# First attention of a two-layer network on one Trainium2 core: four heads a step, value and output weights multiplied out per head

### What is the reference?

```python
q = (x @ wq).reshape(b, s, H, HD).transpose(0, 2, 1, 3)   # k and v alike
gk = (g_tok @ wk).reshape(b, -1, H, HD).transpose(0, 2, 1, 3)   # gv alike
att = jnp.einsum('bhwqd,bhwkd->bhwqk', qw, kw) * SCALE    # windows of 128
att = jnp.where(cm, neg, att)                             # causal in the window
p = jax.nn.softmax(att, axis=-1)
local_out = jnp.einsum('bhwqk,bhwkd->bhwqd', p, vw).reshape(b, H, s, HD)
gp = jax.nn.softmax(jnp.einsum('bhsd,bhgd->bhsg', q, gk) * SCALE, axis=-1)
global_out = jnp.einsum('bhsg,bhgd->bhsd', gp, gv)
out = (local_out + global_out).transpose(0, 2, 1, 3).reshape(b, s, H * HD)
return out @ wo
```

### What was edited?

**Weights.** All four weight matrices are loaded whole (512 KB each) in `setup_block`, in the order wv, wo, wq, wk, and stay. In the first `ln_block`, PE turns wv (8 transposes) after the steps that keep its clock, ACT copies the result, and between the second and third chunk of its own transposes PE makes, for each of the 16 heads, the product of the head's value weight and output weight (128 x 128, contraction over 64). DVE copies these into `vo`. Several patterns and zero fills of `setup_block` go.

**Steps.** A step is four heads on one tile: 64 steps (QUADS x NT). Per step PE makes two masks of 320 columns with a full 128-row identity, then four score products, five transposes instead of three per pair, and five products (four heads, one for the globals of all four) that accumulate straight into the output bank. The values are replaced by `u`, the product of a tile of rows with four heads' `vo` (one product of 512 columns per step). The product with wo, its copy on ACT, and the zero padding of the values go. In steps 4 to 51 PE also projects one q or k chunk of the next four heads per step; `u` and q or k share bank J_B in turn. DVE's order is now: inverses of i-1, maxima of i, copy of the transposes of i-2, copy of `u`. ACT copies both q and k, after its exponentials. POOL also spreads the globals' keys.

**Ahead of the loop** PE projects 16 chunks of q and k, the keys of the globals for all heads, four tiles of `u`, and the globals' `u` (16 products of 32 rows of output). The other 12 tiles of the first `u` are made in steps 0 to 3.

```diff
             for step in range(2, 3 * HALF, 2):
                 pe.wait_ge(variance_steps, step)
                 keep_clock()
+            if first:
+                turn_values()
             for _ in range(FILLERS):
                 keep_clock()
             for c in range(NC):
 
+                if first and c == 2:
+                    multiply_values()
...
-            for i, w in enumerate((a["L0_attn_wq"], a["L0_attn_wk"], a["L0_attn_wv"])):
-                sp.dma_start(m.w_cur[:, 0, i, :], w[:, 0:P]).then_inc(m.w_even_loaded, 16)
+            sp.dma_start(m.wv[:, :], a["L0_attn_wv"]).then_inc(m.wv_loaded, 16)
+            sp.dma_start(m.wo[:, :, :], a["L0_attn_wo"].rearrange("(k p) d -> p k d", p=P)).then_inc(m.wo_loaded, 16)
+            sp.dma_start(m.wq[:, :], a["L0_attn_wq"]).then_inc(m.wq_loaded, 16)
+            sp.dma_start(m.wk[:, :], a["L0_attn_wk"]).then_inc(m.wk_loaded, 16)
...
+                for j in range(2):
+                    nc.tensor.matmul(m.psum[:, bank + j, 0:2 * WL], m.identb[:, :], m.mask[:, :], start=True, stop=False)
+                for p in range(2):
                     for j in range(2):
+                        half = slice(j * HD0, (j + 1) * HD0)
+                        mm = nc.tensor.matmul(m.psum[:, bank + j, p * WL:(p + 1) * WL], qs[half, p, t * P:(t + 1) * P], kx[half, p, t, :],
+                                              start=False, stop=(p == 1))
+                mm.then_inc(scores_ready, 1)
...
+            def weigh(w):
+                r, t = w // NT, w % NT
+                pe.wait_ge(pt_saved, w + 1)
+                pe.wait_ge(u_saved, w + 1)
...
+                y = m.psum[:, Y_B, t % TPB * D:(t % TPB + 1) * D]
+                nc.tensor.matmul(y, pt[:, w % 2, LOCAL:TW], gu[:, r, :], start=True, stop=False)
+                for k in range(4):
+                    mm = nc.tensor.matmul(y, pt[:, w % 2, k * P:(k + 1) * P], u[:, t, k, :], start=False, stop=(k == 3))
+                mm.then_inc(y_ready, 1)
...
+            for i in range(STEPS + WEIGH):
+                if i == 1:
+                    pe.wait_ge(globals_saved, 2)
+                if i < STEPS:
+                    score(i)
+                for n, bank in EARLY.get(i, ()):
+                    pe.wait_ge(u_saved, bank_before(n, bank) + 1)
+                    project_u(n, bank)
+                if 0 <= i - TURN < STEPS:
+                    if i == TURN:
+                        pe.wait_ge(u_saved, 10)
+                    turn(i - TURN)
+                if later(i):
+                    if i == LAG:
+                        pe.wait_ge(u_saved, NT)
+                    else:
+                        r, c, p, what = qk_job(i - 1)
+                        pe.wait_ge(q_saved if what == "q" else k_saved, qk_count(r, c, p))
+                    project_u(i - LAG + NT, J_B)
+                if 0 <= i - WEIGH < STEPS:
+                    if i == WEIGH:
+                        pe.wait_ge(u_saved, 13)
+                    weigh(i - WEIGH)
+                if later(i):
+                    pe.wait_ge(u_saved, i - LAG + NT + 1)
+                    project_qk(*qk_job(i), J_B)
```

More of the change, by code:

```diff
@@ L124, in _ @@
                 nc.scalar.activation(m.std[:, own], m.rstd[:, own], ACT.Sqrt).then_inc(std_ready, 1)
+            if first:
+                for k in range(2):
+                    act.wait_ge(wv_turned, k + 1)
+                    nc.scalar.activation(m.wv_T[:, k * BANK:(k + 1) * BANK], m.psum[:, m.WV_B[k], :], ACT.Copy).then_inc(wv_saved, 1)
             for c in range(NC):
@@ L275, in job @@
[L275 to L280, removed]
+        STEPS = QUADS * NT
+        TURN, WEIGH, LAG = 2, 3, 4
+        S_B, T_B, Y_B, J_B = 0, 4, 6, 7
+        HIDDEN_B, SCORE_B, GK_B, GU_B = 0, 0, 1, 2
+        QK_RING = (1, 2, 3)
+        FIRST_U = 4
+        EARLY = {0: ((4, 4), (5, 5), (6, 6), (7, 7)), 1: ((8, 4), (9, 5), (10, 6), (11, 7)), 2: ((12, 6), (13, 7)), 3: ((14, J_B), (15, J_B))}
@@ new lines, in later, with qk_job, qk_count, bank_before @@
+        def later(i):
+            return LAG <= i < STEPS - NT + LAG
+        def qk_job(i):
+            n = i - LAG + NT
+            return n // NT, n % NT // TPB, n % TPB // 2, "qk"[n % 2]
+        def qk_count(r, c, p):
+            return r * 2 * NC + 2 * c + p + 1
+        def bank_before(n, bank):
+            jobs = [(k, 4 + k) for k in range(FIRST_U)] + [job for i in sorted(EARLY) for job in EARLY[i]]
+            return max(k for k, own in jobs if own == bank and k < n)
+        def score_view(i):
+            return m.psum[:, S_B + i % 2 * 2:S_B + i % 2 * 2 + 2, 0:2 * WL].rearrange("p j (k c) -> p j k c", k=2)
@@ L282, in _ @@
         @block.sync
         def _(sp):
[L284 to L293, removed]
@@ new lines, in _ @@
+            pe.wait_ge(m.wq_loaded, 16)
+            pe.wait_ge(m.wk_loaded, 16)
+            n = 0
+            for c in range(NC):
+                for p in range(2):
+                    for what in "qk":
+                        if n >= len(QK_RING):
+                            before = n - len(QK_RING)
+                            pe.wait_ge((q_saved, k_saved)[before % 2], before // 2 + 1)
+                        project_qk(0, c, p, what, QK_RING[n % len(QK_RING)])
+                        n += 1
@@ L525, in _ @@
-            for i in range(LAG, ROUND + LAG):
-                step(LAST, i, more=False)
+            choose_token()
+            dve.wait_ge(globals_ready, 1)
+            nc.vector.tensor_copy(gk[:, :, :].rearrange("p k g -> p (k g)"), m.psum[:, GK_B, 0:PAIRS * G0]).then_inc(globals_saved, 1)
+            for n in range(FIRST_U):
+                save_u(n, 4 + n)
+            dve.wait_ge(globals_ready, 2)
+            nc.vector.tensor_copy(gu[:, :, :].rearrange("p r d -> p (r d)"), m.psum[:, GU_B, :]).then_inc(globals_saved, 1)
@@ new lines, in _ @@
+            pool.wait_ge(globals_saved, 1)
+            spread(0, slice(0, NT))
+            for i in range(STEPS):
+                pool.wait_ge(rtotal_ready, i + 1)
+                for cols, own in ((slice(0, LOCAL), slice(0, 4)), (slice(LOCAL, TW), slice(4, 8))):
+                    prw = pr[:, i % 4, cols].rearrange("p (k c) -> p k c", k=4)
+                    rb = rtotal[:, i % 4, own].rearrange("p (k o) -> p k o", o=1).broadcast_to(list(prw.shape))
+                    mm = nc.gpsimd.tensor_tensor(prw, prw, rb, ALU.mult)
+                mm.then_inc(probs_ready, 1)
+                r, t = i // NT, i % NT
+                if t % TPB == TPB - 1 and r + 1 < QUADS:
+                    spread(r + 1, slice(t + 1 - TPB, t + 1))
```

436 lines of the change are left out of this document (168 added, 268 removed).

### What did one profiled run look like?

How to read it: one execution, slowest core, us unless ns; L and a number is a source line. 1 busy time by engine, 2 the same in 40 slices (tenths; PEclk the granted TensorE clock), 3 DMA queues, 4 the chain that set the end, 5 groups by cost and what they waited for, 6 DMA issues and landing times. The chain is left out here.

```text
span 1280.1 us, 26488 instructions
## 1 busy us (share of the span) xinstructions
PE 1226.9 (96%) x10129; PEld 674.3 (53%) x10129; DVE 974.2 (76%) x1668; ACT 876.7 (68%) x2401; POOL 185.8 (15%) x366
## 2 busy tenths in 40 slices
PE   7999999999986879999999999999999999998999
PEld 5777777777864645533333333333333333334677
DVE  6566666666677977999999999999999999936300
ACT  3666566656646520388888888888888888895542
POOL 2333333333345030000000000010000000000100
PEclk9999999999997999999999999999999999998999
DMA  3200000000000031001110001100011000000100
GB/s 83 74 10 10 6 6 10 10 1 4 2 1 1 1 142 39 19 24 51 38 38 25 24 32 39 38 25 22 33 38 38 23 25 32 22 6 1 38 17 17
DMA packets 24891, 34.04 MB, mean 27 GB/s; under 512 B 6685, under 2 KB 18749, under 8 KB 22526
## 3 DMA queue, kind: packets, MB, share of 16 engines
q1 hardware_dynamic: 24766, 32.35, 7.7%
HBM read 24.86 MB, written 5.24 MB: 24 GB/s over the span
## 5 line engine op out<-in xcount | busy, mean ns | idle before, releaser
L1247 DVE TENSOR_REDUCE rowmax<-psum 128x1 f32<-128x1024 f32 x512 | 616.5, 1223 | 32.4 <-PE psum L1100 24.8
L1352 ACT ACTIVATE pb<-psum 128x512 f32<-128x512 f32 x1024 | 554.2, 596 | 74.4 <-PE psum L1145 53.8
L1100 PE MATMUL psum<-kf,qf 64*128 64x512 f32 x1024 | 374.9, 446 | 0.5 <-DVE rowmax L1247 0.4
L1145 PE MATMUL psum<-qf,kf 64*128 64x512 f32 x1024 | 371.8, 444 | 1.1 <-DMA qf<-nT 0.9
L1130 PE MATMUL psum<-pb,vx 128*32 128x256 f32 (+1 forms) x3968 | 323.8, 398 | 3.6 <-issue 3.6
L1145 PEld LDWEIGHTS psum<-qf,kf 64*128 64x128 f32 x1024 | 153.2, 184 | 210.6 <-ACT pb L1352 190.4
L1130 PEld LDWEIGHTS psum<-pb,vx 128*32 128x32 f32 x3968 | 78.5, 107 | 183.5 <-ACT pb L1352 92.5
L548 ACT ACTIVATE pr<-psum,nmax 128x128 f32<-128x128 f32 x256 | 93.8, 366 | 114.5 <-DVE nmax L489 114.4
L1100 PEld LDWEIGHTS psum<-kf,qf 64*128 64x128 f32 x1024 | 152.1, 184 | 14.1 <-DVE rowmax L1247 12.2
L580 POOL TENSOR_TENSOR pr<-pr,rtotal 128x256 f32<-128x256 f32 (+1 forms) x256 | 110.5, 452 | 237.5 <-DVE rtotal L497 237.5
L488 DVE TENSOR_REDUCE nmax<-psum 128x2 f32<-128x256 f32 x128 | 53.7, 420 | 64.8 <-PE psum L349 64.8
(11 more groups left out here) (222 smaller groups left out, 1391.3 us busy)
## 6 DMA issues: line engine op xcount, KB each, us to landing
qf<-q_parts SPq DMA_DIRECT2D x62, 128.0 KB
kf<-k_parts SPq DMA_DIRECT2D x62, 128.0 KB
k_parts<-parts SPq DMA_DIRECT2D x4, 512.0 KB, 3.2
q_parts<-parts SPq DMA_DIRECT2D x4, 512.0 KB, 4.4
x<-in_L_attn_x SPq DMA_DIRECT2D x2, 512.0 KB, 4.7
cos<-cos_table SPq DMA_DIRECT2D x1, 1024.0 KB
sin<-sin_table SPq DMA_DIRECT2D x1, 1024.0 KB
sumsT<-acc SPq DMA_DIRECT2D x60, 16.0 KB
```

The lines of the kernel that those rows point to most:

```text
L1100: mm = nc.tensor.matmul(m.psum[:, M_B + (u % 2) * 2 + n % 2, :], qf[ROWS, b, t * P:(t + 1) * P], kf[ROWS, b, c * BANK:(c + 1) * BANK], sta ...
L1145: nc.tensor.matmul(m.psum[:, bank, :], kf[SCORES, b, t * P:(t + 1) * P], qf[SCORES, b, c * BANK:(c + 1) * BANK], start=True, stop=True).th ...
L1247: nc.vector.tensor_reduce(rowmax[:, g % 2, u // 2, u % 2:u % 2 + 1], m.psum[:, M_B + (u % 2) * 2:M_B + (u % 2) * 2 + 2, :].rearrange("p b ...
L1352: nc.scalar.activation(pb[:, s % 3, c, :], m.psum[:, bank_of[(s, c)], :], ACT.Exp, scale=SCALE).then_inc(exp_ready, 1)
```

### What were the times without the change?

| what | value |
|---|---|
| time of the three runs, median (lowest to highest) | 1281.02 us (1280.77 to 1283.27) |
| span of the profiled execution | 1280.1 us |
| busy, whole span: PE, DVE, ACT, POOL | 96%, 76%, 68%, 15% |
| mean granted clock of TensorE | 0.983 of full |
| first and last score product of the first attention | 30.1 us, 359.1 us |
| last add into the residual in it | 366.3 us |

### What was predicted before the run?

PE's issued products were taken to bound the first attention. First scores at 43.9, steps 0 to 3 to 61.9, 48 steps of 4.57 to 281.3, loops of 3.7 to 326.6, last add 331.5: 1281.0 - 34.8 = 1246 us, range 1231 to 1267.

### Did it help?

Faster: a run takes 2.6% less time than it did.

The kernel after takes **1248.8 us** (median of 5), the kernel before beside it 1281.0: a ratio of 0.974, 95% interval 0.9725 to 0.9756. On a second chip the same kernel took 1246.8 against 1280.7, 0.974 again (0.9723 to 0.9763). Forecast were 1246 and a range of 1231 to 1267. Every execution on record takes 1.7 to 1.9 us more than its own span; the 0.9 ahead of the prediction sets a median beside the span of one execution.

What follows compares the result with a forecast made beforehand.

Steps and rivals of the forecast that it cites:

- The new step on PE: First attention, steps 4 to 51: PE's products add up to 4.57 us a step, against 5.21 for the same work before.
- change-over of 0.10: Within each PE step: a separate 0.10 us between the last product and the next scores, counted as its own term.
- rival B: Steps with projections: changes between full-height masks and half-height scores cost more, step 5.0 us, total 1266; chance 0.09.
- It fits by 0.1: Steady step: DVE copies `u` by 3.5 us, PE is busy until 3.6, so PE's projection need not wait.
- rival C: Steady steps: the softmax loop with ACT's q or k copy sets a slower pace; at 5.2 us, 1296; chance 0.07.
- The loop of the last 12 steps: Steps without projections: inverse, maxima, exponentials, inverse set the pace at 3.7 us, where PE needs 2.85.
- rival A: Last 12 steps: PE's idle time lets the clock fall, costing up to 24 us, total 1270; chance 0.09.
- The start: Setup: with fewer patterns and no DVE fills, the first statistics start at 5.8 us instead of 6.36.
- surcharge of 2.0 for low clock: The 16 projections ahead of the loop: 2.0 us added to 13.8 because the first come at low clock.
- The globals' products: Ahead of the loop: sixteen products of 32 output rows at 0.22 us each, 3.5 us, with bounds 0.9 and 3.5.
- rival D: Better case: masks and scores at lower bound, column groups side by side, less at the front, 1232 us; chance 0.10.
- Nothing behind it changes.: Everything after the first attention's last add takes the same time, so its 34.8 us gain carries through whole.

Runs made afterwards that it cites:

- experiment 3: The kernel after with the two causal mask products of each step left out: 1233.3 us.
- experiment 4: The kernel after with one more DVE reduction over 512 columns in each step, into a tile nobody reads: 1281.3 us.
- experiment 2: The kernel after with DVE's maxima of step i put ahead of the inverses of i-1: 1241.5 us, ratio to the kernel before 0.9686.
- Experiment 7: The kernel after with the loads of wo, wq and wk issued in the first normalisation instead of the setup: 1246.5 us.
- experiment 5: The kernel after with the products of the globals' values issued column group by column group instead of going round the four groups: 1251.4 us.
- (8): The kernel after with 64 filler products issued as two halves of 256 columns, to move the instruction packets: 1243.1 us, ratio to the kernel before 0.9711.
- after_again: The kernel after, unchanged, run and profiled once more on a second chip: 1246.8 us.

### Why was the prediction right, step by step?

The direction, the mechanism and the size were right: 1246 against 1248.8 and 1246.8. That it is so close is partly luck: the first attention gained 3.9 us more than the sum had, and 3.5 were lost behind it, where the sum had nothing.

- **The new step on PE.** Forecast 4.57, measured 4.547, over 48 steps 1.1 us less. Inside, the masks were put too low (0.28; they take 0.36), the scores a little low (0.70; 0.75), the transposes too high (0.65; 0.60), and the change-over of 0.10 is no item of its own: experiment 3 finds 0.09 of it in the masks' place. So rival B, steps of 5.0, is refuted.
- **The waits.** "It fits by 0.1": seen as 0.12 in the trace and measured by experiment 4 as 0.10. No wait stood in the steady step, so rival C is refuted; but experiment 4 also shows how near it was: 0.6 more on DVE and the time is that of before.
- **The loop of the last 12 steps.** Forecast 3.7, measured 3.62, and its cause, the inverse ahead of the maxima, shown by experiment 2. It costs 8.7 us of the possible gain.
- **The clock in those steps (rival A).** It stays at 1.00 with PE busy for 27.8 of 32 us, so rival A is refuted.
- **The start.** Forecast 5.8, measured 7.0. This step failed: it took the setup's patterns and fills for what the barrier waits for, and costed the loads at nothing. SP issues four whole weights ahead of the barrier, 0.43 to 0.58 us each, and the barrier waits for the last. Experiment 7 moves three of them behind it and gets 5.5.
- **The normalisation and the first projections.** First projection at 19.8, forecast 18.6: the 1.2 of the start. The 32 passes of the new value products took 1.98, forecast 2.4. The surcharge of 2.0 for low clock was hardly needed: the 16 projections took 14.5 instead of 15.8, the clock between 16 and 20 us being 1.00 here and 0.64 before. Whether the value products, which now fill PE's time there, are the reason was not tried.
- **The globals' products.** Forecast 3.5, "the nearest row"; measured 1.01. This term was mis-sized. The lower bound of 0.9 was the right end. By experiment 5, 1.4 of the 2.5 us are the order of issue and 1.1 are that a pass with 32 columns of weights is shorter in any order. It is the one gain of rival D that came. The Trainium skill (TensorE: Matmul & The Clock Gate, Part 3) says that products in different column groups run at the same time; by this pair of runs neighbours of different groups do overlap here, and the sum by it, 2.6 us lower, would have been right for this term.
- **First masks** at 41.5 instead of 43.9, steps 0 to 3 18.4 instead of 18.0, the 48 steps behind them 1.1 less than forecast and what follows these 0.8 less: the last add at 327.6 instead of 331.5. The gain there is 38.7 and not 34.8.
- **"Nothing behind it changes."** This step failed. It is right of the code and wrong of the time: in the kernel after the instruction packets fall onto the second attention's loads, 3.5 us, and moving them away brings it back (8). That PE has fewer instructions ahead of it is what moved them there is likely, since 128 more moved them by the 6.6 us that were worked out. These 3.5 us are why the time came out at the forecast though the first attention beat it by 3.9.

The medians of the two sets differ by 2.0 us, their lowest times by 0.7 (1247.3 and 1246.6). No trace here explains the difference.

### What carries over to other kernels?

When PE is never idle, count its passes from start to start; then write down, for each other engine's queue, what stands between a wait and the next release, because utilisation (58% here) hides a slack of 0.1 us. Where a queue holds two operations for different steps, look at which waits for what once the covering work ends: swapping two of them was worth 8.7 us over the last 12 steps and the tail. And when a change's gain shrinks later, in code it doesn't touch, compare the landing times of small loads before blaming noise.

### What did the hardware show that was not expected?

- Small loads of 8 KB landed 1.8 to 1.9 us after their issue in *after_again*, except for six of 32 with an instruction packet starting 0.7 to 1.3 us behind them: 2.2 to 3.8. The packets' period (13.25 us) is close to a third of the loop's (40.0), so the collision repeats. Adding 128 PE instructions in an earlier stage removed it, for 3.4 us.
- The same 32 passes with 32 columns of weights took 1.01 us going round four column groups and 2.39 group by group.
- The first statistics start 0.44 to 0.45 us behind the end of SP's last DMA issue of the setup, in the kernel before, in the kernel after and with three issues fewer, so a DMA issue ahead of it that isn't needed yet costs its 0.4 to 0.6 us in full.
- A wait shown as 0.25 us of idle PE made the step 0.51 us longer.
